# Transposes of queries, keys and reciprocals as ten 64-row tiles behind the product with the values

### Which function is being tuned?

```python
# cross attention: 16 heads of 16 channels in 4 groups, 64 keys a sequence; keys and values are both ctx
scores = einsum('bghsd,bgtd->bghst', heads(layernorm(x)), k) / sqrt(16)
out = einsum('bghst,bgtd->bghsd', softmax(scores), v)
x = x + merge(out) @ Wc.T + bc
# experts: 32 router columns, the 8 best, added up by 8 groups; one dominant expert a group
h = layernorm(x)
w_tg = group_sums(renormalised_top8(softmax(h @ gate_weight.T)))
gate, up = split(einsum('th,goh->tgo', h, gate_up_proj[dominant_experts]))
y = einsum('tgi,ghi->tgh', silu(gate) * up, down_proj[dominant_experts])
x = x + einsum('tg,tgh->th', w_tg, y)
```

### Which lines change?

Each 128-row transpose of queries, keys and reciprocals becomes two of 64 rows, one for the upper and one for the lower half of the partitions. The lower half's results go to other banks: queries and keys to banks 1 and 3, reciprocals to banks 0 and 2. The reciprocals' transposes come right behind the values, then queries and keys; all their waits now stand ahead of the values, which wait for both subtractions of pair `s`. The down product, in bank 2, waits until the reciprocals have been copied out. ScalarE's copies read two banks each.

```diff
-            def q_both(p):
-                pe.wait_ge(xn1_ready, p + 1)
-                for hp in range(2):
-                    mm = pe.transpose(A[:, 1, hp * P:(hp + 1) * P], xn1[:, hp, :, :].rearrange("p g c -> p (g c)"),
-                                      ident[:, :])
-                mm.then_inc(q_t, 1)
-            def k_both(p):
-                pe.wait_ge(cs_ready, p + 1)
-                pe.transpose(A[:, 1, 2 * P:3 * P], CS[:, :, :, :].rearrange("p g a d -> p (g a d)"),
-                             ident[:, :]).then_inc(k_t, 1)
+            def row_tiles(out_of, src_of, n):
+                for j in range(n):
+                    for i in range(2):
+                        rows = slice(S * i, S * i + S)
+                        m = pe.transpose(out_of(i, j), src_of(rows, j), ident[rows, rows])
+                return m
+            def queries_t():
+                row_tiles(lambda i, j: A[:, 1 + 2 * i, j * S:(j + 1) * S],
+                          lambda rows, j: xn1[rows, j, :, :].rearrange("p g c -> p (g c)"), 2).then_inc(q_t, 1)
+                row_tiles(lambda i, j: A[:, 1 + 2 * i, 2 * S:3 * S],
+                          lambda rows, j: CS[rows, :, :, :].rearrange("p g a d -> p (g a d)"), 1).then_inc(k_t, 1)
+            def recs_t():
+                row_tiles(lambda i, j: A[:, 2 * i, D + j * S:D + (j + 1) * S],
+                          lambda rows, j: RB[rows, j, :, :].rearrange("p h d -> p (h d)"), 2).then_inc(r_t, 1)
...
                 if s is not None:
-                    pe.wait_ge(sub_ready, 2 * s + 1)
-                if v is not None:
-                    values(v)
-                prepare(prep[1])
+                    pe.wait_ge(sub_ready, 2 * s + 2)
                 if nxt is not None:
-                    q_both(nxt)
-                    k_both(nxt)
+                    pe.wait_ge(xn1_ready, nxt + 1)
+                    pe.wait_ge(cs_ready, nxt + 1)
                 if v is not None:
                     pe.wait_ge(rb_ready, v + 1)
-                    for hp in range(2):
-                        mm = pe.transpose(A[:, 0, D + hp * P:D + (hp + 1) * P], RB[:, hp, :, :].rearrange("p h d -> p (h d)"), ident[:, :])
-                    mm.then_inc(r_t, 1)
+                    values(v)
+                    recs_t()
+                if nxt is not None:
+                    queries_t()
+                prepare(prep[1])
...
                 if d is not None:
-                    if s is not None:
-                        pe.wait_ge(sub_ready, 2 * s + 2)
+                    if v is not None:
+                        pe.wait_ge(rt_ready, v + 1)
                     down_half(d, 0)
                     down_half(d, 1)
...
-                act.activation(QT[:, :, :, :].rearrange("p hp b t -> p (hp b t)"), A[:, 1, 0:D], ACT.Copy).then_inc(qt_ready, 1)
+                act.activation(QT[:, :, :, :].rearrange("p hp b t -> p b hp t"),
+                               A[:, 1:4:2, 0:2 * S].rearrange("p b (hp t) -> p b hp t", hp=2), ACT.Copy).then_inc(qt_ready, 1)
...
-                    m = act.activation(KT[:, a, :, :].rearrange("p b k -> p (b k)"), A[:, 1, D:D + P], ACT.Copy,
-                                       scale=own[:, a:a + 1])
+                    m = act.activation(KT[:, a, :, :], A[:, 1:4:2, 2 * S:3 * S], ACT.Copy, scale=own[:, a:a + 1])
...
-                    act.activation(RT[:, :], A[:, 0, D:2 * D], ACT.Copy).then_inc(rt_ready, 1)
+                    act.activation(RT[:, :].rearrange("p (hp b t) -> p b hp t", hp=2, b=2),
+                                   A[:, 0:3:2, D:D + 2 * S].rearrange("p b (hp t) -> p b hp t", hp=2),
+                                   ACT.Copy).then_inc(rt_ready, 1)
```

More of the change, by code:

```diff
@@ L509, in _ @@
             pe.wait_ge(ident_ready, 1)
-            q_both(0)
-            k_both(0)
+            pe.wait_ge(xn1_ready, 1)
+            pe.wait_ge(cs_ready, 1)
+            queries_t()
             schedule(pe, step)
```

### Where does the old version spend its time?

How to read it: one execution, slowest core, us unless ns; L and a number is a source line. 1 busy time by engine, 2 the same in 40 slices (tenths; PEclk the granted TensorE clock), 3 DMA queues, 4 the chain that set the end, 5 groups by cost and what they waited for, 6 DMA issues and landing times.

```text
span 399.7 us, 12550 instructions
## 1 busy us (share of the span) xinstructions
PE 376.0 (94%) x3730; PEld 336.9 (84%) x3730; DVE 344.8 (86%) x1138; ACT 219.9 (55%) x658; POOL 227.4 (57%) x339
## 2 busy tenths in 40 slices
PE   1777989999999999999999999999999999999995
PEld 1555878889989988889989988889988999999984
DVE  2887899999999999999999999999999999896751
ACT  2554566555565666555556666555556566655430
POOL 2513266666555566666555566666555566555552
PEclk9997999999999999999999999999999999999998
DMA  7712101111111111111111111111111111001000
GB/s 182 172 41 41 24 10 35 33 36 36 36 20 23 36 36 33 33 36 36 36 23 27 29 36 34 34 34 36 36 32 24 23 21 22 19 18 21 14 13 29
DMA packets 54869, 14.59 MB, mean 37 GB/s; under 512 B 44962, under 2 KB 54850, under 8 KB 54850
## 3 DMA queue, kind: packets, MB, share of 16 engines
q1 hardware_dynamic: 52130, 13.65, 15.8%
q10 hardware_dynamic: 2720, 0.71, 0.8%
HBM read 10.14 MB, written 4.19 MB: 36 GB/s over the span
## 4 chain that ended last, share of the span: by engine, by line
PE 87%; DVE 5%; issue 2%; SPq 2%; POOL 1%; DMA 1%; ACT 1%; POOLq 0%; DVEq 0%
PE U L388 12%; PE U L390 11%; PE U L389 11%; PE B L504 7%; PE B L365 7%; PE A L406 6%; PE A L405 6%; PE A L404 6%; PE B L397 5%; PE A L353 5%; PE A L374 4%; PE A L336 2%; PE A L477 2%; PE U L494 2%; DMA GU_raw<-in_L_ffn_gate_up_proj 1%
## 5 line engine op out<-in xcount | busy, mean ns | idle before, releaser
L388 PE MATMUL U<-WU_hi,X_hi 128*128 128x384 f32 (+1 forms) x256 | 96.3, 376 | 1.1 <-DVE X_lo L771 0.9
L389 PE MATMUL U<-WU_lo,X_hi 128*128 128x384 f32 (+1 forms) x256 | 87.4, 342 | 0.0
L390 PE MATMUL U<-WU_hi,X_lo 128*128 128x384 f32 (+1 forms) x256 | 87.4, 341 | 0.0
L830 POOL TENSOR_TENSOR GW<-GT,WG 128x384 f32<-128x384 f32 x64 | 52.9, 827 | 52.6 <-DVE WG L763 52.6
L550 ACT ACTIVATE GT<-U 128x192 f32<-128x192 f32 x128 | 42.8, 335 | 65.1 <-PE U L390 63.7
L796 POOL TENSOR_TENSOR rs<-ag,half 128x1 f32<-128x1 f32 x64 | 35.1, 549 | 62.8 <-DVE ag L618 62.8
L834 POOL TENSOR_TENSOR AW<-AU,GW 128x384 f32<-128x384 f32 x64 | 64.3, 1004 | 6.2
L543 ACT ACTIVATE PT<-B 128x512 f32<-128x512 f32 x64 | 38.9, 608 | 31.6 <-PE B L365 31.6
L406 PE MATMUL A<-DN_hi,AT_lo 128*128 128x256 f32 x192 | 54.4, 283 | 0.0
L404 PE MATMUL A<-DN_hi,AT_hi 128*128 128x256 f32 x192 | 54.4, 283 | 0.0
L405 PE MATMUL A<-DN_lo,AT_hi 128*128 128x256 f32 x192 | 54.3, 283 | 0.0
(11 more groups left out here) (81 smaller groups left out, 850.4 us busy)
## 6 DMA issues: line engine op xcount, KB each, us to landing
out<-X SPq DMA_DIRECT2D x32, 128.0 KB, 1.7
X<-in_x SPq DMA_DIRECT2D x28, 128.0 KB, 2.1
VB<-in_ctx SPq DMA_DIRECT2D x128, 16.0 KB, 2.1
GU_raw<-in_L_ffn_gate_up_proj SPq DMA_DIRECT2D x8, 192.0 KB, 4.6
CTX<-in_ctx SPq DMA_DIRECT2D x28, 32.0 KB, 1.8
DN_raw<-in_L_ffn_down_proj SPq DMA_DIRECT2D x8, 96.0 KB, 2.9
X<-in_x ACTq DMA_DIRECT2D x1, 256.0 KB, 2.9
WC_raw<-in_L_xattn_Wc ACTq DMA_DIRECT2D x4, 64.0 KB, 4.4
```

Of the source, the lines that this page charges most:

```text
L388: pe.matmul(o, X2_hi[:, k, :], WU_hi[:, k, cols], start=(k == 0), stop=False)
L389: pe.matmul(o, X2_hi[:, k, :], WU_lo[:, k, cols], start=False, stop=False)
L390: m = pe.matmul(o, X2_lo[:, k, :], WU_hi[:, k, cols], start=False, stop=(k == KC - 1))
L830: pool.tensor_tensor(GW[:, cols].rearrange("p (g i) -> p g i", i=I), GT[:, cols].rearrange("p (g i) -> p g i", i=I), WG[:, n * h:(n + 1) * ...
```

### What were the times without the change?

| | before |
| --- | --- |
| time, median of three | 400.73 us (400.57 to 402.16) |
| profiled execution | 401.46 us, span 399.7 us |
| PE (TensorE matmul) busy | 376.0 us, 94% |
| PEld (TensorE weight load) busy | 336.9 us, 84% |
| DVE (VectorE) busy | 344.8 us, 86% |
| ACT (ScalarE) busy | 219.9 us, 55% |
| POOL (GpSimd) busy | 227.4 us, 57% |
| PE in the chain that ended last | 87% |

### Did it help?

Run time went up by 1.9%.

The kernel takes 408.70 us (408.03 to 410.43) against 401.45 us before the change in the same series, 7.25 us more by the medians. The ratio of the mean times is 1.0187, 95% interval 1.0142 to 1.0232. The profiled execution took 410.43 us, span 408.6 us.

The account below looks back on a forecast made before the run. TensorE, busy for 94% of the span, was taken to bound the kernel. Per step 0.26 us won less 0.18 lost gives 0.08, 2.5 us in 32 steps; predicted 399.0 us, between 395.5 and 406.0.

Parts of the forecast that it names:

- the one on the new wait: Ahead of the values: waiting for VectorE's second subtraction should just be free, as it ends at 200.99 and values start at 201.17.
- the five pairs of transposes: Behind the values: ten 64-row tiles, two of a pair side by side, take half of 0.52 us, winning 0.26 us.
- a further change of tile shape: Between values and up piece: into 64-row tiles and out again, two idle gaps instead of one, adding about 0.18 us.
- The strongest case against: At the transposes: a pair's weight loads go one after the other, losing 0.18 us a step, about 406.5 us; slower: 0.30.

### Why was the prediction wrong?

The forecast was 399.0 us, a little faster; measured were 408.7 us, 1.0187 times the time before.

**The main cause**, 4.6 of the 7.25 us, lies in the loop. The new wait for VectorE's second subtraction stands at the head of TensorE's waits ahead of the product with the values, and it is the one that ends last. In a turn of the loop, register arithmetic and the waits for reciprocals, probabilities, keys and queries follow it and are worked off only when it has ended. Meanwhile the weight loads sit idle: 0.40 us a turn ahead of the values instead of 0.17, and the turn takes 11.41 us instead of 11.21, 23 times. With nothing but that wait moved behind the three for queries, keys and reciprocals the idle time was 0.20 us, the turn 11.19 us and the time 405.58 us; what is left there over the kernel before, 4.1 us, isn't in the turn but in the start (the third pair's copy for the experts came at 67.15 instead of 61.32 us), and no run shows why it is that much. With the four waits put off to the last of the eight products the turn took 11.15 us and the kernel 402.55 us, 6.15 us less than with the change. How much of the idle time is the register arithmetic and how much the waits themselves wasn't tried apart.

**The step that failed** is the one on the new wait: it was called just free, since the subtraction ended at 200.99 and the values started at 201.17 us. Both times were read rightly, and the wait alone is indeed free: with it in place, and only the three operand waits (for queries, keys and reciprocals) put off, the idle time was back at 0.17 us and the kernel took 402.52 us. The three operand waits ahead of the values without it cost only 0.04 us a turn. What was left out is what stands in the queue between the late wait and the first matmul. From the end of the subtraction to the first load of the values it is 0.50 us in a turn of the loop that was looked at. It is 0.27 us in a step behind the loop, where the program has constants in place of registers and the wait for the subtraction stands last, on the first matmul itself. On this, the Trainium skill, "Perfetto Trace Analysis", section "Sequencer Loop", says: a sequencer reads its instructions in turn, hands engine instructions to a queue where they wait for their semaphores, and executes control instructions itself. The trace agrees in this much: with the three operand waits on the transposes' own matmuls, as before the change, the idle time ahead of the values was 0.17 us; with the same waits ahead of the values, behind the late wait and with register arithmetic between, it was 0.40 us.

**The tiles** did about what was forecast. The forecast's sum was 0.26 us won on the five pairs of transposes and 0.18 us lost on a further change of tile shape, so 0.08 us a step won. (Over 32 steps that gives 400.73 - 2.5 = 398.2 us; the forecast stood 0.8 us above its own sum, without a reason.) Measured with the waits put off and the weight preparation put back, the turn fell from 11.21 to 11.15 us, 0.06 us. In the trace of the change the weight loads of the first two pairs, of the next two and of the last start 0.12 us apart (197.48, 197.60, 197.72), so a pair takes 0.06 us and five 0.30 instead of 0.52; and from there to the up piece's load at 197.93 it is 0.15 us. Each term was a little off, 0.22 won and 0.15 lost, and the sum held. The strongest case against, that the two loads of a pair go one after the other, did not come: the two loads for the keys, 139 ns each, took 0.14 us together, and 50 of them in 25 steps kept the weight loader busy for 3.6 us, half of what they add up to. On the shape, the Trainium skill, "TensorEngine Tiling (Array Packing)", section "Key Properties", says that changing the tiling mode drains TensorE; the trace agrees in that the weight loads sat idle for 0.20 us on entering the 64-row tiles behind the values, and that the next full load came 0.15 us after the end of the pairs. Over 23 turns the gain is 1.3 us, 0.3%, within the interval of that run (0.9957 to 1.0019), so the kernel's time alone doesn't show it.

**The start**, to which the other 2.6 us are left, wasn't looked at in the forecast: the diff also moves a part of the weight preparation behind the transposes. With the waits put off, putting the preparation back took the median from 402.55 us to 400.44 us, some 2 us, at the edge of what these runs can tell: against the kernel before, the intervals of the two are 1.0003 to 1.0054 and 0.9957 to 1.0019. In the two traces, 3.6 us apart, 2.7 us arose in the first three pairs, where the third pair's copy for the experts came at 61.18 instead of 63.90 us (61.32 before the change), and most of the rest behind the thirtieth pair's. With the waits left as changed, putting the preparation back gave nothing that could be measured (408.39 against 408.70 us), and that copy came at 63.72 us. So, as far as single traces show, either of the two is enough to make the start late. A longer stretch at half the clock goes with it: with the preparation behind, the granted clock stands at 0.50, 1.2 GHz, from 30 to 35 us, where it is 1.00 with all put back, and the first product with `Wc` takes 2.08 us instead of 1.13. In the trace of the change it is 0.60 from 25 to 30 us and 0.50 from 30 to 35, before the change 1.00 and 0.98. From 25 to 30 us TensorE was busy for 2.02 us with the preparation behind, against 2.96 with all put back. Whether and how the delays of the first step lead to that fall wasn't tried apart.

### What carries over to other kernels?

A wait that is free alone may cost when something has to be worked off behind it: here the late wait cost nothing by itself and 0.24 us a turn with register arithmetic and other waits between it and the first matmul. So put the wait that ends last at the end of the list, or let each wait ride on the instruction that needs it, above all in a loop, where register arithmetic stands between them. When a diff gathers waits in one place, count the instructions between the last of them to end and the first matmul, in the program as it was built: here the same lines of the kernel gave another order of waits in the loop than in a step behind it. And look at the first steps apart from the loop: here they were late by 2 to 3 us of 400, with a longer stretch at half clock, for a change whose forecast looked at the loop alone.

### What was not expected of the hardware?

Two groups of waits ahead of the product with the values, the one for the second subtraction and the three for queries, keys and reciprocals, cost 0.00 and 0.04 us of idle a turn alone. They cost 0.24 us together, with the late one in front: idle ahead of the values was 4.2, 5.1 and 10.1 us in 25 turns. And pairs of 64-row transposes really run beside each other, loads included, at 0.06 us a pair, but the shape change on leaving them (0.15 us) takes back most of the 0.22 us that five pairs gain.
